# Decoder layer, one core: a reordered opening with a fixed first key chunk

**Trace summary.** One profiled execution on the slowest core, in us unless ns is written; L12 is line 12 of the kernel. 1 busy time (PEld: TensorE's weight loads), 2 busy tenths in 40 slices (PEclk: granted clock), 3 DMA queues, 4 the chain that ended last, 5 costly groups with the idle time before them and its releaser, 6 DMA issues.

```text
span 462.1 us, 9823 instructions
## 1 busy us (share of the span) xinstructions
PE 437.0 (95%) x3405; PEld 366.7 (79%) x3405; DVE 368.6 (80%) x511; ACT 299.8 (65%) x619; POOL 88.5 (19%) x105
## 2 busy tenths in 40 slices
PE   1979999999999999999999999999999999999994
PEld 0868888888887779978897787878878787878793
DVE  5695777777778886748887998898989898998863
ACT  1535666666666843566454878877777878787752
POOL 5400000000000014000025150505032230505002
PEclk9988999999999999999998999999999999999998
DMA  8891110010000652420000299999999999999002
GB/s 260 272 354 49 32 24 23 23 23 23 23 23 3 211 200 92 172 102 4 1 1 1 75 391 386 386 386 387 384 339 346 353 307 347 309 352 322 19 1 91
DMA packets 43537, 82.02 MB, mean 177 GB/s; under 512 B 3064, under 2 KB 4216, under 8 KB 43512
## 3 DMA queue, kind: packets, MB, share of 16 engines
q1 hardware_dynamic: 39320, 75.85, 46.8%
q10 hardware_dynamic: 4192, 5.83, 3.8%
HBM read 80.58 MB, written 1.10 MB: 177 GB/s over the span
## 4 chain that ended last, share of the span: by engine, by line
PE 85%; DVE 7%; DMA 3%; issue 2%; ACT 2%; DVEq 0%; SPq 0%; POOL 0%; ACTq 0%
PE po L1595 18%; PE pk L1595 11%; PE pv L1595 10%; PE pk L1239 8%; PE pv L1249 6%; PE ps L1265 5%; PE ps L1327 3%; PE pv L1265 3%; PE po L1621 3%; PE ps L1320 2%; PE po L1340 2%; PE po L1265 2%; DMA att_w<-in_wv 2%; PE pk L1265 1%; PE ps L1640 1%
## 5 line engine op out<-in xcount | busy, mean ns | idle before, releaser
L1184 DVE TENSOR_TENSOR w_lo<-att_w,w_hi 128x2048 fp32r<-128x2048 f32 x60 | 138.0, 2309 | 21.2 <-ACT w_hi L684 21.2
L684 ACT CAST w_hi<-att_w 128x2048 fp32r<-128x2048 f32 x60 | 115.1, 1918 | 15.5 <-PE po L1595 15.5
L475 ACT ACTIVATE big_a<-ps,negm 128x128 f32<-128x128 f32 x176 | 62.0, 393 | 0.0
L1595 PE MATMUL po<-w_hi,ht_hi 128*128 128x512 f32 (+1 forms) x128 | 50.0, 391 | 0.0
L1595 PE MATMUL po<-w_hi,ht_lo 128*128 128x512 f32 (+1 forms) x128 | 48.7, 380 | 0.0
L1595 PE MATMUL po<-w_lo,ht_hi 128*128 128x512 f32 (+1 forms) x128 | 48.6, 380 | 0.0
L1239 PE MATMUL pk<-ctx_s,att_w 128*128 128x128 f32 x352 | 42.1, 278 | 0.1
L1239 PEld LDWEIGHTS pk<-ctx_s,att_w 128*128 128x128 f32 x352 | 40.2, 192 | 2.4 <-issue 2.3
L475 ACT ACTIVATION_READ_ACCUMULATOR big_a<-ps,negm 128x1 f32 x176 | 41.0, 233 | 0.0
L867 DVE TENSOR_REDUCE mc<-ps 128x8 f32<-128x1024 f32 x22 | 26.9, 1221 | 11.3 <-PE ps L1320 11.3
L412 POOL COPY q_now<-qk 128x512 f32 x10 | 6.1, 612 | 115.5 <-PE ps L1320 115.5
(11 more groups left out here) (333 smaller groups left out, 1031.7 us busy)
## 6 DMA issues: line engine op xcount, KB each, us to landing
att_w<-in_w SPq DMA_DIRECT2D x64, 1024.0 KB, 7.2
ctx_s<-in_ctx_t SPq DMA_DIRECT2D x11, 256.0 KB, 2.7
x_s<-in_x SPq DMA_DIRECT2D x4, 256.0 KB, 3.9
att_w<-in_wq SPq DMA_DIRECT2D x1, 1024.0 KB, 8.4
att_w<-in_wk SPq DMA_DIRECT2D x1, 1024.0 KB, 10.6
att_w<-in_wv SPq DMA_DIRECT2D x1, 1024.0 KB, 7.8
att_w<-in_sv ACTq DMA_DIRECT2D x1, 1024.0 KB, 7.5
att_w<-in_wo ACTq DMA_DIRECT2D x1, 1024.0 KB, 8.3
```

The source lines that it names most:

```text
L475: ins = a.activation(big_a[:, h], ps[:, c, g * P:(g + 1) * P], ACT.Exp, bias=negm[:, h:h + 1], accum_out=sums[:, h:h + 1])
L684: a.copy(w_hi[:, i % SLOTS], att_w[:, i]).then_inc(hi_ok, 1)
L1184: v.tensor_tensor(w_lo[:, i % SLOTS], att_w[:, i], w_hi[:, i % SLOTS], ALU.subtract).then_inc(lo_ok, 1)
L1595: ins = mm(dst, l, r, start=start and i == 0, stop=i == len(terms) - 1, skip_group_check=True)
```

**Starting point.**

| | before |
|---|---|
| median of 3 runs (lowest to highest) | 461.32 us (460.08 to 464.03) |
| profiled execution: own time, span in the profile | 463.8 us, 462.1 us |
| busy PE, DVE, ACT, POOL | 437.0, 368.6, 299.8, 88.5 us |
| chain that ended last, by engine | PE 85%, DVE 7%, DMA 3%, issue 2%, ACT 2% |

**Reference program.**

```python
def _L0_xattn_ref(tgt, mem, attn_bias, memory_key_padding_mask, Wq_w, Wq_b, Wkv_w, Wkv_b, out_w, out_b):
    q = (tgt @ Wq_w.T + Wq_b).reshape(b, sq, NUM_HEADS, HEAD_DIM)
    kv = (mem @ Wkv_w.T + Wkv_b).reshape(b, sk, 2, NUM_HEADS, HEAD_DIM)
    k, v = (kv[:, :, 0], kv[:, :, 1])
    scores = jnp.einsum('bthd,bshd->bhts', q, k * scale)
    scores = scores + attn_bias[:, None, None, :]
    pad = jnp.where(memory_key_padding_mask, 0.0, -jnp.inf)   # keys whose mask is False are left out
    attn = jax.nn.softmax(scores + pad[:, None, None, :], axis=-1)
    return jnp.einsum('bhts,bshd->bthd', attn, v).reshape(b, sq, EMBED_DIM) @ out_w.T + out_b

x = x + _L0_xattn_ref(_layernorm(x), ctx_1024, fside_BxS2_0, mask_BxS2_bk0, ...)
x = x + _L0_attn_ref(_layernorm(x), ...)
x = x + _L0_ffn_ref(_layernorm(x), gate_w, w1, w2)   # top rows per expert, gelu MLP, weighted scatter-add
```

**Modification.** The chunk list is altered so that the first chunk is always number 15, the last one of batch 0, which is never skipped; it can be fetched before the table exists. Batches 0 to 2 are normalized on ScalarE, batch 3 on VectorE; all turns go before `k_project(0)`, into other banks; products of ones fill TensorE's start and the gaps between turns (`keep_warm`). The wk load goes ahead of wq, the key chunk between them, and then wv, sv and wo, all on SyncE's queue; sq, sk and so follow chunk 1's load. The query weight is split in halves, and the query products go by term: all high x high, then high x low, then low x high. One quarter of the first chunk's value products goes ahead of its scores. The low part of the output weight wo is made in quarters inside and behind chunk 0. The four bias vectors arrive in one load.

```diff
         @block.sync
             for b in range(B):
                 sp.dma_start(x_s[:, b], x[b]).then_inc(in_x[b], 16)
+            sp.dma_start(wk_s, wk.rearrange("(k p) n -> p k n", p=P)).then_inc(in_wk, 16)
+            sp.dma_start(ctx_s[:], ctx_t[FIRST]).then_inc(ctx_in, 16)
             sp.dma_start(wq_s, wq.rearrange("(k p) n -> p k n", p=P)).then_inc(in_wq, 16)
-            sp.dma_start(wk_s, wk.rearrange("(k p) n -> p k n", p=P)).then_inc(in_wk, 16)
+            for dst, w, landed in ((wv_s, wv, in_wv), (sv_s, sv, in_sv), (wo_s, wo, in_wo)):
+                sp.dma_start(dst, w.rearrange("(k p) n -> p k n", p=P)).then_inc(landed, 16)
...
+            for c in range(STRIPS):
+                sp.dma_start(bias3[c * DH:c * DH + 3, :], kb_3[FIRST:FIRST + 1]).then_inc(bias_in, 16)
+            sp.dma_start(rows3, kb_3[:]).then_inc(rows_out, 16)
...
-            load_chunk(0)
-            sp.dma_start(wv_s, wv.rearrange("(k p) n -> p k n", p=P)).then_inc(in_wv, 16)
+            sp.wait_ge(k_mm, 1)
+            sp.wait_ge(ctx_lo_ok, 1)
+            load_chunk(1)
+            for dst, w, landed in ((sq_s, sq, in_sq), (sk_s, sk, in_sk), (so_s, so, in_so)):
+                sp.dma_start(dst, w.rearrange("(k p) n -> p k n", p=P)).then_inc(landed, 16)
...
-            with sp.Fori(0, last) as t:
+            with sp.Fori(1, last) as t:
         @block.gpsimd
+            g.affine_select(out=tri[:], in_=tri[:], compare_op=ALU.not_equal, fill=1.0, base=-FIRST,
+                            pattern=[[0, NJ]], channel_multiplier=1).then_inc(pchain, 1)
+            g.memset(tri[:, FIRST:FIRST + 1], 0.0).then_inc(consts, 1)
...
-            inverse_roots(0)
+            shifts(0)
         @block.scalar
-            split_att(0)
-            for b in range(B):
-                transposed(0, b)
...
-            split_chunk(0)
...
-            load_att(sv_s, sv, in_sv)
-            split_att(1)
-            load_att(wo_s, wo, in_wo)
-            split_att(2)
-            for dst, w, landed in ((sq_s, sq, in_sq), (sk_s, sk, in_sk), (so_s, so, in_so)):
-                load_att(dst, w, landed)
+            normed_first(0)
+            normed_first(1)
+            transposed(0, 0)
+            normed_first(2)
+            act.dma_start(bo_b[:], bo.partition_broadcast(P)).then_inc(in_bo, 16)
+            transposed(0, 1)
+            split_chunk(0)
+            transposed(0, 2)
+            transposed(0, 3)
+            query_split(0)
+            query_split(1)
...
+            split_att(0)
+            split_att(1)
...
             act.wait_ge(q_mm, KC)
-            split_att(3)
+            split_att(2)
         @block.vector
+            normed_batch(3, normed_fourth)
+            for b in range(B):
+                transposed(0, b)
             dve.wait_ge(table_mm, 1)
...
             split_chunk(0)
+            dve.wait_ge(in_bo, 16)
+            for b in range(B):
+                ins = v.tensor_tensor(x_s[:, b], x_s[:, b], bo_b[:], ALU.add)
+            link(ins)
+            dve.wait_ge(in_cols, 16)
+            k_evacuate(0)
+            query_split(0)
+            query_split(1)
+            split_att(0)
             split_att(1)
-            dve.wait_ge(in_cols, 80)
-            k_evacuate(0)
             queries(0)
-            dve.wait_ge(in_bo, 16)
-            for b in range(B):
-                ins = v.tensor_tensor(x_s[:, b], x_s[:, b], bo_b[:], ALU.add)
-            link(ins)
             queries(1)
-            split_att(2)
             queries(2)
             queries(3)
-            split_att(3)
...
+            def output_split(k):
+                w, slot, _ = SPLITS[2]
+                dve.wait_ge(att_hi_ok, 3)
+                ins = v.tensor_tensor(w_lo[:, slot, k], w[:, k], w_hi[:, slot, k], ALU.subtract)
         @block.tensor
+            def keep_warm(n):
+                for i in range(n):
+                    mm(banks[0].rearrange("p (g k) -> p g k", g=KC), ones3[:], ones3[:].unsqueeze(1).broadcast_to([P, KC, P]),
+                       start=True, stop=True, skip_group_check=True)
+            pe.wait_ge(pchain, 4)
+            keep_warm(12)
+            pe.wait_ge(consts, 8)
             pe.wait_ge(act_ok, 1)
-            mm(pv[0:NJ, 0:1], tri[:], idx[:, 7:8], start=True, stop=True).then_inc(place_mm, 1)
+            mm(listed[0:NJ, 0:1], tri[:], idx[:, 7:8], start=True, stop=True).then_inc(place_mm, 1)
+            turn_batch(0, 0)
+            keep_warm(2)
+            turn_batch(0, 1)
+            keep_warm(5)
+            turn_batch(0, 2)
+            turn_batch(0, 3)
...
-            for b in range(B):
-                turn_batch(0, b)
-            pe.wait_ge(in_wk, 16)
-            k_project(0)
-            pe.wait_ge(tr_lo_ok[0], B)
-            pe.wait_ge(att_lo_ok, 1)
-            project_t(2, banks[0:4], q_mm)
+            pe.wait_ge(tr_hi_ok[0], B)
+            for g in range(KC):
+                pe.wait_ge(wq_hi_ok, g // 2 + 1)
+                if g == KC - 1:
+                    pe.wait_ge(tr_lo_ok[0], B)
+                query_terms(w_hi, tr_hi, g, first=True)
+            for g in range(KC):
+                query_terms(w_hi, tr_lo, g)
+            for g in range(KC):
+                pe.wait_ge(wq_lo_ok, g // 2 + 1)
+                query_terms(w_lo, tr_hi, g, end=True).then_inc(q_mm, 1)
+            pe.wait_ge(att_lo_ok, 1)
+            v_project(0, 0)
+            pe.wait_ge(q_first, 4)
             pe.wait_ge(q_out, 4)
             scores(0)
-            pe.wait_ge(att_lo_ok, 2)
-            for k in range(KC):
+            for k in range(1, KC):
                 v_project(0, k)
             chunk(0, False)
```

More of the change, by code:

```diff
@@ L31 @@
 MASKED = 1.0e30
+FIRST = NCH - 1
 EPS_LN = 1e-5
@@ L167, in decoder_layer @@
         gate_total = pv[:, 0:E]
+        listed = ps[:, 2]
         def logits_of(b):
@@ L172, in decoder_layer @@
         rows3 = nc.dram_tensor("rows3", [NJ, 3, P], BF16, kind="Internal").ap()
-        in_mask, in_wk, in_wv, in_bo, in_sb, in_gate, in_cols = (sem(f"in_{n}") for n in (
-            "mask", "wk", "wv", "bo", "sb", "gate", "cols"))
+        in_mask, in_wk, in_wv, in_bo, in_sb, in_gate, in_cols, in_bv = (sem(f"in_{n}") for n in (
+            "mask", "wk", "wv", "bo", "sb", "gate", "cols", "bv"))
         in_wq, in_wo, in_sq, in_sk, in_sv, in_so = (sem(f"in_{n}") for n in ("wq", "wo", "sq", "sk", "sv", "so"))
         att_hi_ok = sem("att_hi_ok"); att_lo_ok = sem("att_lo_ok")
+        wq_hi_ok = sem("wq_hi_ok"); wq_lo_ok = sem("wq_lo_ok")
         in_x = [sem(f"in_x{b}") for b in range(B)]
@@ L191, in decoder_layer @@
         normed = [sem(f"normed{i}") for i in range(5)]
+        normed_fourth = sem("normed_fourth")
         tr_mm = [sem(f"tr_mm{i}") for i in range(5)]
@@ L322, in _ @@
             sp.wait_ge(v_mm, last + 2)
-            sp.wait_ge(att_lo_ok, 4)
+            sp.wait_ge(att_lo_ok, 3)
             for i in range(2 * NQ):
                 if i == 4:
+                    sp.wait_ge(att_lo_ok, 4)
+                if i == 5:
                     sp.wait_ge(att_lo_ok, 5)
-                if i == 5:
-                    sp.wait_ge(att_lo_ok, 6)
                 if i == 6:
@@ L494, in turned_second, with normed_first, query_split @@
                 a.copy(big_b[:, KC:2 * KC].rearrange("p h k -> p (h k)"), ps[:, 1]).then_inc(pt_act, 1)
+            def normed_first(b):
+                act.wait_ge(shift_ok, b + 1)
+                a.activation(norm[:, b], x_s[:, b], ACT.Identity, bias=shift[:, b:b + 1], scale=rstd[:, b:b + 1]).then_inc(normed[0], 1)
+            def query_split(half):
+                cols_h = slice(half * HALF, (half + 1) * HALF)
+                act.wait_ge(in_wq, 16)
+                a.copy(w_hi[:, 2, :, cols_h], wq_s[:, :, cols_h]).then_inc(wq_hi_ok, 1)
             def normed_cross(b):
-                act.wait_ge(shift_ok, b + 1)
+                act.wait_ge(shift_ok, B + b + 1)
                 a.activation(norm[:, b], x_s[:, b], ACT.Identity, bias=shift[:, b:b + 1], scale=rstd[:, b:b + 1]).then_inc(normed[2], 1)
@@ L512, in _ @@
             act.dma_start(kb_s[:], key_bias).then_inc(in_mask, 16)
[L513 to L518, removed]
+            act.dma_start(cols[:], bias_cols).then_inc(in_cols, 16)
             def split_chunk(t):
@@ L564, in _ @@
             transposed(2, 1)
-            split_att(4)
+            split_att(3)
             transposed(1, 3)
@@ L570, in _ @@
             transposed(2, 3)
-            split_att(5)
+            split_att(4)
             for c in range(KC):
@@ L755, in negated_mean, with normed_batch @@
                 link(v.tensor_scalar(aggr[:, b, 0:1], aggr[:, b, 0:1], -1.0, None, ALU.mult))
-            def normed_batch(i, b):
-                dve.wait_ge(rstd_ok, (i and B) + i // 4 * B + b + 1)
+            def normed_batch(b, done):
+                dve.wait_ge(rstd_ok, b + 1)
                 v.tensor_scalar(norm[:, b], x_s[:, b], aggr[:, b, 0:1], rstd[:, b:b + 1],
```

(107 more changed lines are left out.)

38 lines of the change are left out of this document (19 added, 19 removed).

**Effect.** New time over old: 0.9886, so faster.

| | before | after |
|---|---|---|
| median (lowest to highest), 6 runs each | 461.27 us (460.08 to 464.03) | 456.59 us (455.65 to 457.30) |
| ratio, 95% interval | | 0.9886 (0.9860 to 0.9911) |
| profiled execution: own time, span | 463.8 us, 462.1 us | 456.3 us, 454.6 us |

The kernel is 1.1% faster: 4.7 us by the medians. The two profiled executions are 7.5 us apart, which is more; the profile of before is of one of its slower executions, and why is part of the answer.

What follows compares the result with a forecast made beforehand. TensorE was taken to bound the kernel from the second chunk on. Gains of 1.8 (earlier start), 1.4 (shorter wait) and 2.1 us (clock), less 0.3 us, left 5.0 us and 456.3 us, range 453.3 to 460.0.

Steps and rivals of the forecast that it cites:

- Whatever moment chunk 1's key projection gets is carried to the end one for one: From the second chunk on: TensorE is 9.93 of 10 us busy, so an earlier first steady product shortens the kernel equally.
- the low part of wo: In and behind chunk 0: this 2.28 us of work now falls there, with VectorE 5.78 of 10 us busy; 0.3 us lost.
- The first key projection starts 1.8 us earlier: Opening: turns skip waiting for all VectorE statistics and norms, chunk and wk come first; start 13.2 instead of 15.01 us.
- The wait ahead of the scores shrinks from 2.64 to 1.2 us: TensorE ahead of the scores: two whole splits still precede VectorE's query evacuations, three value products move forward; gain 1.4 us.
- The third term: Scores and twelve value products: with the shorter gap the clock stays at its upper level, 4.9 instead of 7.0 us; gain 2.1.
- the sum of 5.0 us: Whole kernel: gains of 1.8, 1.4 and 2.1 us, less 0.3 us for wo's low part, giving 456.3 us.
- The strongest case against: Opening: late weights, queued turns and VectorE's longer run keep TensorE waiting 4 us or more, clock halved; about 463 us.

**Why the prediction was right.**

The main cause of the gain is that the scores of the first chunk start 3.4 us earlier: at 29.30 us, against 32.65 to 32.77 us in three profiles of the kernel before. With the 0.7 us of value products that now run ahead of them, chunk 1's key projection starts 4.2 us earlier than in the profile of the kernel before whose clock did not fall (32.70 for 36.88 us), and the loop carries that on; 4.7 us is the measured difference of the medians. The new order of loads, with the key weight and a first chunk that needs no table ahead of the query weight, is a necessary part of it: with that order alone undone the kernel took 459.82 us, ratio 0.9962, where the changed kernel has 456.59 us and 0.9886. The scores then started at 33.54 us and chunk 2's key projection at 47.58 instead of 43.43 us, no earlier than in that profile of the kernel before (47.52 us). The order acts twice there: the first key projection starts 2.7 us earlier, and TensorE is spared an idle stretch of 3.1 us, behind which the projection took 6.72 us instead of 3.81 (granted clock 0.69 from 10 to 20 us). The second step belongs to the run with the order undone: in the three profiles of the kernel before the first projection took 3.85 to 4.55 us.

It is not the only necessary part. With one weight split moved on VectorE from ahead of the four query evacuations back to between the second and the third, and nothing else, the changed kernel took 460.05 us, ratio 0.9951. The two undone alone give back 3.2 and 3.5 us by the medians, together more than the whole gain. So these two are links that must both be short, not shares that add up; that fits the chains, of which two end within a microsecond of each other ahead of the scores.

Step by step:

- Whatever moment chunk 1's key projection gets is carried to the end one for one: right, to within 0.6 us. It was 7.0 us earlier in the two profiles that the result compares, chunk 2's 6.9 us, and the spans differ by 7.5 us; against the profile without a fall of the clock the lead is 4.1 us at chunk 2 and 3.8 us in the span. With the low part of wo split inside and behind chunk 0, the step from chunk 1 to chunk 2 takes 10.57 us instead of 10.47: 0.1 us lost where 0.3 was taken.
- The first key projection starts 1.8 us earlier: right in kind, too small. It started at 11.78 us, not 13.2, which is 3.2 to 3.6 us earlier than in three profiles of the kernel before. The turns took 0.66 us a batch instead of about 0.9 and were done by 10.6 us, and the key weight and the chunk had landed by 11.8. Of the lead the query products kept 2.2 to 3.3 us, since they then waited 0.8 us for the high part of the query weight, now loaded later. Of the reasons given, that the turns and the operands come sooner, the undone load order bears out the second; how much the earlier turns give by themselves was not measured, though before the change the projection followed the turns with at most 0.5 us between in three profiles, so they were needed as well. In a fourth, of that kernel with spare products further on, it waited 1.1 us for the chunk.
- The wait ahead of the scores shrinks from 2.64 to 1.2 us, since it is set by query evacuations that sat behind weight splits: the shrinking was right (0.78 us listed), its value was not general. In two further profiles of the kernel before this wait was 1.6 and 2.0 us and ended with the transfer of the bias rows, which the change also shortens, by taking chunk 0's rows straight from SBUF. With one split moved away and nothing else, the kernel before took 463.0 us, ratio 1.0035: no gain. Putting a split back between the evacuations cost the changed kernel 3.5 us by the medians (460.05 us); the same wait with spare products in it cost 1.3 us (457.88 us).
- The third term is the clock, 2.1 us, as 7.0 us for scores and value products less 4.9 at full clock: this was the mis-sized term. At full clock the same work took 4.1 us, so in the profile that it was read from the fall cost 2.9 us. But two more profiles of the kernel before showed 1.5 us and nothing, and spare products in its wait, which kept the clock at 1.00 in the profile, left the median at 461.10 beside 461.03 us (ratio 1.0001, 0.9977 to 1.0025). By that interval preventing the fall gains 1.1 us at most, if the filling itself costs nothing.
- The errors cancel. Without the clock, the lead of the query products and the shorter wait give together 4.0 to 4.2 us in each of the three profiles of the kernel before, where 1.8 + 1.4 = 3.2 us was forecast; that leaves about 0.6 of the 4.7 us for the clock, where 2.1 was forecast. So the sum of 5.0 us stood near the measured 4.7 by luck: the total was better than its parts.
- The strongest case against, a TensorE that waits 4 us for late weights, did not come: the longest wait in the opening of the changed kernel was 0.85 us once the work on x had begun.

What stays open: how often the clock falls in the runs of the kernel before, and what else spreads them over about 4 us. The fall costs up to 2.9 us where it comes. But part of the spread has other causes: three profiles differ by up to 1.6 us behind the point that the opening hands on, and some of the slowest runs, of 463.2 to 463.4 us, have among the highest mean clocks (0.994 and 0.995). How the gain divides among the load order, turns fed by both ScalarE and VectorE, direct bias rows and the shorter wait was not measured, and since at least two of these links are needed at once, the gain has no single division.

**What to carry to other kernels.**

When the loop behind an opening is bound by one engine, ask at which moment its first steady instruction starts, and order the loads by when that engine consumes them, not by size or by who splits them. When several chains end close together, undoing one part shows that it is needed, not what share it has: two single parts undone here gave back 3.2 and 3.5 us of a gain of 4.7. A late load can cost more than its delay when TensorE idles for it: here the projection that started 2.7 us late ended 5.6 us late, at a lower clock, and 4.2 us of that reached the loop. Read a term that hangs on the clock from more than one profile: of three profiles of one kernel, one had no fall, and the fall of 2.9 us in the worst of them is not what the median pays.

**What the runs showed of the hardware.**

The column of the granted clock does not show TensorE's first slow stretch. Of the first twelve spare products of ones in the kernel after, each of 512 columns, the weight loads stand 0.43 us apart at first and closer later (timeline, weight loads):

```profile
2.18 0.15 PEld L1345 LDWEIGHTS ps<-ones 128*128 128x128 bf16 x1 [0.28 <-issue]
2.61 0.15 PEld L1345 LDWEIGHTS ps<-ones 128*128 128x128 bf16 x1 [0.28 <-issue]
...
5.17 0.15 PEld L1345 LDWEIGHTS ps<-ones 128*128 128x128 bf16 x1 [0.28 <-issue]
5.50 0.10 PEld L1345 LDWEIGHTS ps<-ones 128*128 128x128 bf16 x1 [0.18 <-issue]
```

512 columns in 0.43 us are 1.2 GHz; products of the same width in the query stage are 0.23 us apart (16 in 3.7 us), the upper level. Yet the window from 0 to 12 us gives a granted clock of 1.00. Read the start of a kernel by the spacing of like products, and the clock column only behind it. The Trainium skill, in "TensorE: Matmul & The Clock Gate", Part 1, says that "the default state is throttled, and activity releases the throttle", and that the point of the change differs from run to run. By these rules, the traces agree: the spare products above start at the lower rate, those between the turns run at about the upper one (five in 1.24 us), and the first key projection took 3.85, 4.26 and 4.55 us in three profiles of the kernel before.

The fall itself is seen window by window in the first profile of the kernel before, where TensorE's last query product ended at 30.06 us (busy us of PE, PEld, DVE, ACT and POOL, then the granted clock, the DMA share and GB/s):

```profile
31.00:32.00 1.00, 0.00 (x0) 0.00 (x0) 1.00 (x4) 0.99 (x1) 0.00 (x0) 1.00 0.97 377
32.00:33.00 1.00, 0.30 (x4) 0.30 (x8) 1.00 (x2) 0.00 (x0) 0.00 (x0) 0.58 1.06 408
33.00:34.00 1.00, 1.00 (x24) 0.91 (x24) 1.00 (x1) 0.00 (x0) 0.00 (x0) 0.50 1.06 412
...
38.00:39.00 1.00, 1.00 (x4) 0.71 (x4) 0.09 (x1) 0.00 (x0) 0.00 (x0) 0.51 0.00 0
39.00:40.00 1.00, 1.00 (x7) 0.86 (x6) 0.12 (x1) 0.07 (x1) 0.00 (x0) 1.00 0.00 0
```

The clock stays down (0.50) for 6 us after TensorE is fully busy again. And waits of nearly one length do not fare alike: behind 2.63 us in the changed kernel with a weight split moved back between the query evacuations it stayed at 1.00, behind 2.64 us here it fell, and behind 2.04 us in another run of the same kernel it fell for a shorter time.
